# A latent attention kernel: order of the first unit, a tile's weighing in two halves, extra products on TensorE, and a later start of GpSimd's fills

**Profile.** The page is one execution under the profiler, slowest core; times in us unless marked ns, Lnnn a source line. Parts: engine busy times, 40 slices in busy tenths (PEclk is TensorE's granted clock), DMA queues, the critical chain, the costliest instruction groups (busy, mean ns, idle before and its releaser), DMA issues. The chain is left out here.

```text
span 1652.3 us, 36830 instructions
## 1 busy us (share of the span) xinstructions
PE 1229.8 (74%) x14007; PEld 648.0 (39%) x14007; DVE 1169.2 (71%) x2634; ACT 953.3 (58%) x1539; POOL 582.1 (35%) x1039
## 2 busy tenths in 40 slices
PE   2755564466667778999998576776878899998848
PEld 2753454366442222223333265653222222233337
DVE  4348698735768889997775355576888999786235
ACT  2226775322345678888887442244666788878622
POOL 2430078146654331221111564575341111111236
PEclk9977676678569999999999788757999999999869
DMA  9252000021000000000010152000000000000023
GB/s 256 74 175 90 1 4 3 24 67 55 1 3 2 1 2 1 1 2 9 21 28 27 51 138 60 2 1 1 1 2 1 2 1 1 2 1 2 1 76 40
DMA packets 56799, 50.77 MB, mean 31 GB/s; under 512 B 7921, under 2 KB 52066, under 8 KB 56178
## 3 DMA queue, kind: packets, MB, share of 16 engines
q1 hardware_dynamic: 48818, 37.77, 8.2%
q0 software_dynamic: 6864, 9.55, 2.3%
q10 hardware_dynamic: 944, 1.10, 0.2%
HBM read 36.16 MB, written 21.35 MB: 35 GB/s over the span
## 5 line engine op out<-in xcount | busy, mean ns | idle before, releaser
L1902 DVE TENSOR_REDUCE arena<-psum 128x1 f32<-128x512 f32 (+4 forms) x1152 | 681.0, 654 | 141.6 <-PE psum L1708 96.9
L1843 ACT ACTIVATE arena<-psum 128x1024 f32<-128x1024 f32 (+3 forms) x640 | 557.9, 899 | 180.8 <-PE psum L1730 172.0
L1746 PE MATMUL psum<-arena 128*9 128x256 f32 (+2 forms) x4352 | 339.1, 388 | 0.8 <-POOL arena L1962 0.8
L1708 PE MATMUL psum<-arena 64*128 64x128 bf16 (+3 forms) x1664 | 224.9, 319 | 96.4 <-DVE arena L1902 86.1
L1730 PE MATMUL psum<-arena 64*128 64x512 bf16 (+3 forms) x1280 | 228.8, 357 | 22.8 <-ACT arena L1843 15.5
L1962 POOL TENSOR_SCALAR_AFFINE_SELECT arena<-arena 128x256 f32<-128x256 f32 x256 | 103.0, 406 | 369.0 <-ACT arena L1843 365.6
L1708 PEld LDWEIGHTS psum<-arena 64*128 64x128 bf16 x1664 | 69.9, 96 | 274.2 <-DVE arena L1902 233.4
L1730 PEld LDWEIGHTS psum<-arena 64*128 64x128 bf16 x1280 | 63.3, 94 | 175.6 <-ACT arena L1843 77.1
L1746 PEld LDWEIGHTS psum<-arena 128*9 128x9 f32 x4352 | 67.8, 89 | 152.5 <-issue 118.2
L1940 POOL CAST arena<-arena 128x16 bf16<-128x16 f32 x64 | 16.3, 255 | 284.3 <-DVE arena L1907 282.1
L698 ACT ACTIVATE small<-psum,YT 128x128 f32<-128x128 f32 x168 | 52.5, 364 | 93.4 <-PE psum L651 93.2
(11 more groups left out here) (368 smaller groups left out, 2015.1 us busy)
## 6 DMA issues: line engine op xcount, KB each, us to landing
regions<-sorted_rows SPq DMA_DIRECT2D x11, 741.8 KB, 14.1
big_w<-in_w SPq DMA_DIRECT2D x2, 2048.0 KB, 20.3
arena<-taps SPq DMA_DIRECT2D x16, 256.0 KB, 3.4
arena<-taps SPq DMA_DIRECT2D x4, 1024.0 KB, 10.8
ACCn<-regions SPq DMA_DIRECT2D x48, 64.5 KB, 1.8
ACCn<-made_rows SPq DMA_DIRECT2D x12, 256.0 KB, 3.8
w<-in_w SPq DMA_DIRECT2D x2, 1024.0 KB
sorted_rows<-arena SPq DMA_DIRECT2D x1, 1483.5 KB, 14.5
```

What stands on the lines that cost most here:

```text
L1708: mm = pe.matmul(psum[:, bank_of(("max", (v, m + r))), at:at + w], plain_q[v % 2][rows, a, i * P:(i + 1) * P], keys[rows, 2 * hq + a, key: ...
L1746: mm = pe.matmul(psum[32 * hh:32 * hh + 9, O_BANK, lo:hi], values[:, tile_of(v, j), 4 * hq + hh, :], prob[(t + hh // 2) % N_PROB][:, hh % ...
L1843: act.activation(prob[t % N_PROB][:, :, off:GW], both, ACT.Exp, scale=INV_SQRT_HD).then_inc(a_got, 1)
L1902: dve.tensor_reduce(place, rows, AX.X, ALU.max).then_inc(a_max_got, 1)
```

**Starting point.**

| | before |
|---|---|
| median of three runs | 1661.02 us |
| lowest and highest | 1656.43 and 1665.81 us |
| the profiled execution's own time | 1654.05 us |
| its span in the trace | 1652.3 us |
| TensorE busy | 1229.8 us (74%) |
| VectorE busy | 1169.2 us (71%) |
| ScalarE busy | 953.3 us (58%) |
| GpSimd busy | 582.1 us (35%) |
| reductions of maxima on VectorE, 1152 | 681.0 us busy, 141.6 us idle just before them |
| products with the values on TensorE, 4352 | 339.1 us busy |
| granted TensorE clock over the run | 0.864 |

**Computes.**

```python
def mla_attention(x, Wq, Wdkv, Wuk, Wuv, Wo, ln_g, ln_b):
    b, t, _ = x.shape
    q = (x @ Wq.T).reshape(b, t, N_HEADS, HEAD_DIM).transpose(0, 2, 1, 3)
    latent = layernorm(x @ Wdkv.T, ln_g, ln_b)
    k = (latent @ Wuk.T).reshape(b, t, N_HEADS, HEAD_DIM).transpose(0, 2, 1, 3)
    v = (latent @ Wuv.T).reshape(b, t, N_HEADS, HEAD_DIM).transpose(0, 2, 1, 3)
    q = apply_rope(q)
    k = apply_rope(k)
    scores = jnp.einsum('bhqd,bhkd->bhqk', q, k) / np.sqrt(HEAD_DIM)
    causal = jnp.tril(jnp.ones((t, t), dtype=bool))
    scores = jnp.where(causal, scores, -jnp.inf)
    attn = jax.nn.softmax(scores, axis=-1)
    out = jnp.einsum('bhqk,bhkd->bhqd', attn, v).transpose(0, 2, 1, 3).reshape(b, t, D_MODEL)
    return out @ Wo.T

x = x + mla_attention(rmsnorm(x, norm1_w), Wq, Wdkv, Wuk, Wuv, Wo, ln_g, ln_b)
x = x + moe(rmsnorm(x, norm2_w), gate_w, gate_b, W1, b1, W2, b2)
```

**Patch.** Five edits. The shift, scores and what follows of unit 0 are placed 3 items sooner (6 in place of `LEAD`, which is 9). The product of a unit's first tile with the values is made in two halves of 256 queries, as for the other tiles, with the first half alone opening the bank. The second of two query tiles that GpSimd splits at the start is placed behind the chain of unit 0. TensorE gets products of 128x512 whose results nobody reads: 10, 3 and 6 of them ahead of the third tile's scores of the units 13, 14 and 15, and 3 each ahead of the last unit's "out" and group 0's "rows" and "project". GpSimd's fills of the key and query pads wait until the first four row tiles are scaled.

```diff
-            start = [ITEMS_TO[v + 1] + LEAD for v in range(UNITS)] + [N_ITEMS + LEAD + 4 * TILES_OF[-1]]
+            start = [ITEMS_TO[v + 1] + (LEAD if v else 6) for v in range(UNITS)] + [N_ITEMS + LEAD + 4 * TILES_OF[-1]]
...
-                    if j:
-                        places += [(half_at[step] + 0.6, "weigh", (v, j, 0))]
-                    places += [(half_at[step + (0 < j < TILES_OF[v] - 1)] + 0.6, "weigh", (v, j, 1))]
+                    places += [(half_at[step] + 0.6, "weigh", (v, j, 0))]
+                    places += [(half_at[step + (j < TILES_OF[v] - 1)] + (0.6 if j else 0.3), "weigh", (v, j, 1))]
...
-            places += [(0.2, "query", 2), (0.3, "aside", -1), (ITEMS_TO[3] + 24.2, "query", 3)]
+            places += [(0.2, "query", 2), (0.3, "aside", -1), (ITEMS_TO[1] + 0.5, "aside", -2), (ITEMS_TO[3] + 24.2, "query", 3)]
+            places += [(half_at[2 * (TILES_TO[v] + 2)] - 0.41, "spare", n) for v, n in ((UNITS - 3, 10), (UNITS - 2, 3), (UNITS - 1, 6))]
+            places += [(place - 0.01, "spare", 3) for place, kind, x in places if (kind, x) in (("out", UNITS - 1), ("rows", 0), ("project", 0))]
...
+
+                pool.wait_ge(l_rows, NT * B + GT)
                 for part in split_k:
                     own_pool(pool.memset(part[:, :, 48:64], 0.0))
...
-                    lo, hi, t = max(cut(v, j), GW // 2 * half if j else 0), GW // 2 * (half + 1), 2 * (TILES_TO[v] + j)
-                    if j == 0 or half == 0:
+                    lo, hi, t = max(cut(v, j), GW // 2 * half), GW // 2 * (half + 1), 2 * (TILES_TO[v] + j)
+                    if half == 0:
...
-                                           prob[(t + hh // 2) % N_PROB][:, hh % 2, lo:hi], start=(j == 0), stop=(j == TILES_OF[v] - 1),
+                                           prob[(t + hh // 2) % N_PROB][:, hh % 2, lo:hi], start=(j == 0 and half == 0), stop=(j == TILES_OF[v] - 1),
...
-                for event in events:
+                for at, event in enumerate(events):
                     kind, x = event
-                    if kind in ("plain", "shift"):
+                    if kind == "spare":
+                        following = next(e for e in events[at:] if e[0] in ("max", "out", "project", "logits", "place"))
+                        bank_free(following)
+                        keep_warm(bank_of(following), x)
+                    elif kind in ("plain", "shift"):
                         turn_queries(event)
...
-                tiles_beside = {-1: (2, (0, 1)), 0: (2, (2,)), 1: (2, (3,)), 3: (3, (0, 1)), 4: (3, (2, 3))}
+                tiles_beside = {-1: (2, (0,)), -2: (2, (1,)), 0: (2, (2,)), 1: (2, (3,)), 3: (3, (0, 1)), 4: (3, (2, 3))}
```

**Forecast.** VectorE's maxima and TensorE were taken as nearly full through most of the latent attention, so time comes only from edges: 4 us starts, 5 ends, 1 fills, sum 10, cut to 8: 1653 us, range 1642 to 1664 us.

**After the run.** Change in run time: -0.47%.

| | before | after |
|---|---|---|
| median, 13 runs each | 1658.84 us | 1651.95 us |
| lowest and highest | 1653.79 to 1665.81 us | 1643.34 to 1656.10 us |
| after / before | | 0.9953, 95% interval 0.9932 to 0.9973 |
| span of the profiled execution | 1652.3 us | 1651.0 us |
| TensorE busy | 1229.8 us | 1249.1 us |

A forecast was written before the change was run, and what follows sets the result against it.

The forecast's parts named there:

- The term that failed first: Start of each attention: GpSimd's 2.3 us wait goes and the shift turns sooner; 2 us a stage, 4 in all.
- TensorE stands in order behind it, so I count 2 us: Start of each attention: TensorE follows the sooner shift of unit 0, so each stage gains 2 us.
- The second failed term: First tile's product in halves: only moves where the same columns stand, counted as nothing.
- The late fills: Beginning of each stage: VectorE's scaling without GpSimd's fills beside it gains 1.3 us; 0.5 us a stage kept, 1 in all.
- the feared delay of 3 us a stage: Strongest way to slower: fills push GpSimd's query splits back, attention starts later; about 1667 us; chance of slower 0.13.
- the term of the ends: End of each attention: extra products fill TensorE's idle time, work behind runs at fuller clock; 2 and 3 us, 5 in all.

**Why the prediction was right in its sum, and wrong in its terms.**

The main cause of the gain is the products whose results nobody reads, at the end of each attention. They keep TensorE's granted clock at 1.00 (2.4 GHz) through a stretch in which its queue is full. The end of an attention, from the copy of unit 12's result to VectorE's first step on the late rows' mean squares, takes 42.8 us with wide products (the mean of 10 ends, 42.6 to 43.3) and 46.1 us without them or with narrow ones (12 ends, 43.4 to 47.7): 3.2 us a stage, 6.5 us in all. The time at a clock of 0.50 in these ends fell from 3.4 to 16.3 us to none in eight of ten and 3.4 us in two. It is a gain on the mean: three of the twelve ends without wide products took 43.4 to 44.0 us by themselves.

The prediction had counted 2 and 3 us, 5 in all, from a window in which TensorE idles and the slow ones behind it. The mechanism was right, the size a little low. It had priced the fall of the clock in the windows read, and the clock falls again in the last units of the kernel before (0.57 from 897 us, 0.58 from 921 us in the first stage), so the last unit's copy came 6.5 us behind the one before it in place of 5.2. That it is not the place of the products, their waits or their number was shown by making them 4 columns wide in place of 512: the ends went back to 46.4 and 46.6 us. The Trainium skill ("TensorE: Matmul & The Clock Gate", Part 1, "What's actually happening") says that the throttled state is the default and that activity releases it. The ends agree: behind windows with 1.11 and 0.85 busy us of 3 the clock went to 0.66 and 0.50, behind 2.64 and 2.35 it stayed at 1.00. The state-space stage does not, if activity is read as the busy time of the profile: there 5.00 busy us of 5.00 went on at 0.50.

The term that failed first is the start. The prediction took the 2.3 us that GpSimd lost with the second tile of queries as won time, 2 us a stage. The wait did go: GpSimd began the last of the three parts of the maxima 1.9 us behind the last maximum of unit 0 instead of 3.7, and 1.6 instead of 4.7. Yet unit 0's result is copied 22.2 and 21.6 us behind that maximum, 22.1 and 21.9 before, and with the start's edits alone (unit 0 sooner, the second tile of queries behind its chain) the kernel took 1.0009 of the time before (0.9976 to 1.0042). The step that failed is "TensorE stands in order behind it, so I count 2 us". Unit 0's shift, first scores and some of its products moved ahead in the list. Its last products and its copy stand there behind the same maxima of unit 1 as before, and in the first attention these maxima came no sooner: at a clock of 0.50 VectorE waited 1.95 us for TensorE there, 1.28 before, and the long run of maxima began 16.5 us behind the maximum of unit 0 in both kernels.

The second failed term was put at nothing: the first tile's product in halves, of which the prediction said that they "only move where the same columns stand". They do, but the order of the pieces decides how long VectorE waits for its next maximum: in a unit of 16 tiles 0.60 us with the whole product of 1.05 us in front, 0.17 us with half of it. The steps of the units 6, 7 and 8 are shorter by 0.4 us each in all five traces with halves. Between the copies of unit 0 and unit 12 the traces with halves take on the mean 1.9 and 0.9 us less (378.0 and 375.1 us in five traces, 380.0 and 376.0 us in six), and the ends with wide products about 0.3 us less each: some 3.4 us in all. These means hold scatter of the clock. They also hold a loss in the second attention: unit 1's copy comes 42.7 us behind the last maximum of unit 0 in the change's first trace and 39.8 us in the first one of before, as 16.7 us between the copies of the units 0 and 1 passed at a clock of 0.50 instead of 3.4 us. All five traces with halves have this, and both that have the start's edits without halves have 10 us of it; why was not isolated.

The late fills were counted at 0.5 us a stage and gave nothing: the slow row scaling of 2.46 us moved from one group to another (2.47 us). From the stage's first statistics to the first copy of turned queries it takes, in the first attention, 70.4 to 71.8 us without the late fills and 70.4 to 71.7 us with them. So the feared delay of 3 us a stage by these fills did not come either. The fills were never run by themselves.

So the forecast sum of 10 us, cut to 8, was made of 5 for the ends, 4 for the start, 1 for the fills and 0 for the halves. The traces show 6.5 + 0 + 0 + 3.4 = 9.9 us where medians and ratios say 7 to 10 (0.9953, and 0.9940 in a second set; 0.9955 with halves and products only). The time forecast, 1653 us against 1651.95, is right because two missed terms of like size have opposite signs. That is luck in the sum; only the term of the ends was foreseen for its reason. The measured gain of 0.47% lies within 0.5%, which had been given 0.43, against 0.44 for a larger one.

What could not be weighed by whole times: with the products alone the kernel took 0.9977 of the time before (0.9937 to 1.0017), with the change less its products 1.0028 (0.9993 to 1.0063), with narrow products 1.0023 (0.9988 to 1.0058), and with the first tile's product left whole 0.9996 (0.9955 to 1.0036). The stretches say 0.996, 0.998, 0.998 and 0.996. The first and the last lie inside their intervals, the other two just outside, on the slow side. So no whole time shows the halves' 3.4 us by themselves. These kernels were timed beside the kernel before, whose own median moved from set to set (1655.3 to 1664.3 us). The trace of the change less its products was 2.6 us behind the first trace of before at the third stage and lost 3.7 us more in that stage, ahead of all edits; what lengthens these stages was not tried.

The profiled pair shows 1.3 us of the gain because the state-space stage, which the change leaves as it was, took 51.1 us in one and 40.0 us in the other. The kernel before itself has both kinds, 40.0, 39.9 and 49.0 us in three traces, so the change is not needed for the long one. In all eleven traces the length goes with how far ahead of the stage the clock had fallen: 2.8 to 3.1 us in the short ones, 1.9 to 2.3 us in the long ones. That the edits leave the odds of it alone is not shown: it was long in all seven traces with the start's edits or the halves and in one of four without.

**What to carry to other kernels.**

An idle time of the matrix engine that lies ahead of a full stretch can be paid twice, the second time by the clock. Wide products that nobody reads, put inside the wait, cost nothing here and gave the second part back. Where two engines feed each other through a few banks, the longest single piece of work between two feeds is what to cut, even when the sum stays; and a lead at the start of such a pipeline is worth only what the work behind it can follow: here the copy stood behind maxima that came no sooner. Compare stretches, not whole executions, when a gain is under 1% and another stage scatters by as much.

**What the runs showed of the hardware that was not expected.**

- A stage can run at 1.2 GHz for long with TensorE busy the whole time. In the state-space stage of the change's first trace the granted clock stayed at 0.50 for over 20 us with 5.00 of 5.00 us busy, and in other runs of the same code it was at 1.00 some 5 us behind the first product. Between traces it makes 9 to 11 us of some 1655 us. The Trainium skill ("TensorE: Matmul & The Clock Gate", Part 1, "What's actually happening") says that the number of slow products at a start varies from run to run and puts the loss below 1% of a typical span. The traces agree for this stage, with 11.1 / 1652 = 0.7%. What decides it in a run was not isolated; it went with the time from the fall of the clock to the start of the stage.
- All times here scatter by 12 to 22 us in either kernel (1648.8 to 1670.7 us for the kernel before in 35 runs), more than the change is worth, while a stretch at a steady clock repeats within 0.02 us from trace to trace (from unit 7's copy to unit 12's in the second attention: 158.22, 158.22 and 158.23 us in three traces of the kernel before).
